# Attention and a folded butterfly network: two PSUM banks for dense tasks, two for layout A, layout B issued first

**Trace summary.** One profiled execution on the slowest core, in us unless ns is written; L12 is line 12 of the kernel. 1 busy time (PEld: TensorE's weight loads), 2 busy tenths in 40 slices (PEclk: granted clock), 3 DMA queues, 4 the chain that ended last, 5 costly groups with the idle time before them and its releaser, 6 DMA issues.

```text
span 779.5 us, 13348 instructions
## 1 busy us (share of the span) xinstructions
PE 696.5 (89%) x4240; PEld 416.5 (53%) x4240; DVE 564.1 (72%) x1044; ACT 457.3 (59%) x818; POOL 166.6 (21%) x115
## 2 busy tenths in 40 slices
PE   3379988989999999989999999999999999999986
PEld 2235444655556555655556555564555555654564
DVE  3889796678876888678866988677856988667522
ACT  2624666735765567736774567636764567646760
POOL 4030141111521032201511042202411051200130
PEclk9757887999999999999999999999999999999998
DMA  8330002410043002410152003410251004210100
GB/s 337 135 126 1 2 7 76 150 42 2 22 156 92 33 1 108 149 41 1 60 155 79 6 1 110 147 41 1 95 161 43 2 2 140 93 41 3 52 5 27
DMA packets 31332, 53.47 MB, mean 69 GB/s; under 512 B 2997, under 2 KB 16821, under 8 KB 30021
## 3 DMA queue, kind: packets, MB, share of 16 engines
q1 hardware_dynamic: 18864, 39.90, 15.0%
q10 hardware_dynamic: 12436, 13.17, 5.0%
HBM read 14.72 MB, written 4.19 MB: 24 GB/s over the span
## 4 chain that ended last, share of the span: by engine, by line
PE 56%; DVE 16%; ACT 9%; issue 9%; DMA 5%; SPq 3%; DVEq 1%; POOL 0%; ACTq 0%; POOLq 0%
PE banks L977 12%; PE banks L966 10%; PE banks L1053 10%; PE banks L1032 7%; PE banks L940 7%; DVE row_max L695 6%; PE banks L1044 5%; DMA stack<-shift 4%; ACT arena L543 2%; PE banks L955 2%; SPq L353 2%; ACT L550 1%; ACT arena L550 1%; ACT qk_raw L532 1%; ACT L543 1%
## 5 line engine op out<-in xcount | busy, mean ns | idle before, releaser
L543 ACT ACTIVATE arena<-banks 128x512 f32<-128x512 f32 x512 | 275.9, 598 | 164.9 <-PE banks L1044 163.2
L695 DVE TENSOR_REDUCE row_max<-banks 128x1 f32<-128x512 f32 x512 | 324.1, 677 | 46.4 <-PE banks L1032 45.1
L1032 PE MATMUL banks<-stack 48*128 48x512 f32 x512 | 157.5, 514 | 27.8 <-DVE row_max L695 16.2
L1053 PE MATMUL banks<-arena 128*32 128x512 f32 x1024 | 139.2, 616 | 0.0
L1044 PE MATMUL banks<-stack 50*128 50x512 f32 x512 | 128.2, 421 | 6.8 <-DMA stack<-shift 3.5
L1032 PEld LDWEIGHTS banks<-stack 48*128 48x128 f32 x512 | 62.9, 191 | 110.9 <-DVE row_max L695 51.5
L966 PEld LDWEIGHTS banks<-xT_now,w_up 128*128 128x128 f32 x768 | 97.3, 192 | 42.0 <-DVE shift L708 10.7
L966 PE MATMUL banks<-xT_now,w_up 128*128 128x256 f32 x768 | 110.5, 294 | 5.5 <-DVE shift L708 2.6
L977 PEld LDWEIGHTS banks<-w_down,g_parts 128*128 128x128 f32 x768 | 96.3, 196 | 28.3 <-issue 24.5
L977 PE MATMUL banks<-w_down,g_parts 128*128 128x256 f32 x768 | 102.6, 291 | 8.5 <-DVE g_parts L776 7.6
L517 ACT ACTIVATE arena<-banks,gelu_bias 128x256 f32<-128x256 f32 x128 | 53.7, 471 | 63.4 <-PE banks L966 63.4
(11 more groups left out here) (85 smaller groups left out, 562.1 us busy)
## 6 DMA issues: line engine op xcount, KB each, us to landing
stack<-qk_parts SPq DMA_DIRECT2D x128, 192.0 KB
xT_now<-xT SPq DMA_DIRECT2D x8, 1024.0 KB, 7.4
arena<-x_d ACTq DMA_DIRECT2D x8, 512.0 KB, 3.6
out_d<-arena ACTq DMA_DIRECT2D x16, 256.0 KB, 3.2
x_in<-x_d ACTq DMA_DIRECT2D x7, 512.0 KB, 7.1
stack<-shift SPq DMA_DIRECT2D x128, 4.0 KB
fold_b<-w_exp_b_d SPq DMA_DIRECT2D x1, 1028.0 KB, 12.1
con_a<-w_con_d ACTq DMA_DIRECT2D x1, 1024.0 KB, 4.8
```

Source lines behind the costliest of these rows:

```text
L543: nc.scalar.activation(probs[:, kb % 2, 2 * pair + parity, :], ring_b[:, u % RING_B, :], ACT.Exp, scale=SCALE).then_inc(exp_done, 1)
L695: nc.vector.reduce_max(row_max[:, g % 2, parity, pair, qb:qb + 1], ring_a[:, u % RING_A, :], AX.X).then_inc(max_done, 1)
L1032: nc.tensor.matmul(ring_a[:, u % RING_A, :], stack[r:r + PROD, g, 0, slot, qb * P:(qb + 1) * P], stack[r:r + PROD, g, 1, slot, :], start=T ...
L1053: mm = nc.tensor.matmul(ps_o[32 * i:32 * i + 2 * HD, :], v_ones[:, kb, head_of(g, i), :], probs[:, kb % 2, i, :], start=kb == 0, stop=kb = ...
```

**Timings so far.**

- median time of three runs: 773.5 us
- profiled execution, its own time: 781.43 us
- its span: 779.5 us
- granted TensorE clock, mean of the span: 0.95
- TensorE matmuls busy: 696.5 us, 89%
- VectorE busy: 564.1 us, 72%
- ScalarE busy: 457.3 us, 59%
- GpSimd busy: 166.6 us, 21%
- HBM traffic: 24 GB/s over the span

**Task.**

```python
xn = _layernorm(x)                                   # x: 8 x 512 x 256
q, k, v = (xn @ W.T + b, as 16 heads of 16)          # for each of Wq, Wk, Wv
q, k = _apply_rope(q, cos, sin), _apply_rope(k, cos, sin)
attn = softmax(q k^T / 4)                            # 512 x 512 per head
attention = (attn @ v) @ Wo.T + bo
h = xn @ W_exp + b_exp                               # 256 -> 1024
h = gelu(butterfly(h, up_weights) + up_bias)
ffn = butterfly(h, down_weights) @ W_con + b_con + down_bias
out = x + attention + ffn
```

**Patch.** Ring A has two banks instead of three, and the bank that comes free, number 6, is the second one for dense tasks; `BANK` says which tasks use it. A dense task waits only until the last task on its own bank has been emptied. Layout A runs 11 steps ahead instead of 12. In every step TensorE issues layout B ahead of layout A. Several dense tasks and pieces of work of the other engines are put into other steps.

```diff
--- before.py
+++ after.py
@@ -51,8 +51,8 @@
 STEPS = 32
 SLOT = STEPS // GROUPS
 UNITS = 2 * STEPS
-RING_A, RING_B = 3, 3
-LEAD = 12
+RING_A, RING_B = 2, 3
+LEAD = 11
 PROD = 3 * HD
 STACK = PROD + 2
 INNER = 7
@@ -65,22 +65,21 @@
 
 
 DENSE = {
-    1: [("v", 0)], 2: [("v", 1)], 3: [("up", 0)], 4: [("xT", 0)], 5: [("maxT", 1)], 6: [("xT", 1)],
-    7: [("qk", 0)], 8: [("qk", 1)], 9: [("up", 1)], 10: [("qk", 2)], 11: [("qk", 3)], 12: [("up", 2)],
-    13: [("maxT", 2)], 14: [("up", 3)], 15: [("out", 0), ("con", 0)], 16: [("out", 1), ("con", 1)],
-    17: [("con", 2)], 18: [("up", 4)], 19: [("con", 3)], 20: [("up", 5)], 21: [("maxT", 3)], 22: [("up", 6)],
-    23: [("up", 7)], 25: [("down", 0)], 26: [("down", 1)], 28: [("maxT", 4)], 30: [("down", 2)],
-    31: [("down", 3)]
+    1: [("v", 0)], 2: [("v", 1)], 4: [("up", 0)], 5: [("maxT", 1)], 6: [("xT", 0), ("xT", 1)], 7: [("qk", 0)],
+    8: [("qk", 1)], 9: [("up", 1)], 10: [("qk", 2)], 11: [("qk", 3)], 12: [("up", 2)], 13: [("maxT", 2)],
+    14: [("up", 3)], 15: [("out", 0), ("con", 0)], 16: [("out", 1), ("con", 1)], 17: [("con", 2)],
+    18: [("up", 4)], 19: [("con", 3)], 20: [("up", 5)], 21: [("maxT", 3)], 22: [("up", 6)], 23: [("up", 7)],
+    24: [("down", 0)], 26: [("down", 1)], 29: [("maxT", 4), ("down", 2)], 30: [("down", 3)]
 }
 
 
 PLACE = {
-    "leave": 1, "invert": 1, "x_in": 26, "stats": 1, "norm": 3, "rope": (8, 12),
-    "turn": (10, 14), "gelu": (15, 25), "heads": (15, 26), "tails": (19, 29), "out_turn": (22, 6), "store": 18, "x_again": 23
+    "leave": 1, "invert": 2, "x_in": 25, "stats": 1, "norm": 4, "rope": (8, 12),
+    "turn": (10, 14), "gelu": (15, 25), "heads": (15, 26), "tails": (19, 28), "out_turn": (20, 6), "store": 20, "x_again": 22
 }
-POOL_ORDER = ("norm3", "guess", "rope0", "norm0", "rope1", "hidden0", "norm1", "residual", "norm2", "hidden1")
-PE_ORDER = (("A", "B", "D"), ("A", "B", "V", "D"))
-BANK = {}
+POOL_ORDER = ("norm3", "guess", "rope0", "rope1", "norm0", "hidden0", "norm1", "residual", "norm2", "hidden1")
+PE_ORDER = (("B", "A", "D"), ("B", "A", "V", "D"))
+BANK = {("con", 1): 1, ("down", 2): 1, ("down", 3): 1, ("maxT", 1): 1, ("maxT", 3): 1, ("out", 1): 1, ("qk", 1): 1, ("qk", 3): 1, ("up", 1): 1, ("up", 3): 1, ("up", 4): 1, ("up", 5): 1, ("up", 7): 1, ("v", 0): 1, ("xT", 1): 1}
 FRONT = ("xT", "qk")
 FRONT_DENSE = 7
 LN_OPS, ROPE_DVE, ROPE_POOL = 17, 8, 4
```

**Forecast.** TensorE was taken to bound the kernel, so only its stalls could go: 773.5 - 14 - 1.3 + 5.4 + 3 = 766.6 us. The prediction was 767 us, range 752 to 783.

**Outcome.** Faster: a run takes 1.2% less time than it did.

The changed kernel takes 765.67 us (median of 20 runs, 763.64 to 772.91); the kernel before, run beside it, 775.91 us (median of 20, 769.31 to 781.17). The ratio is 0.988, with a 95% interval of 0.986 to 0.9901: about 9.3 us less. The profiled execution spans 765.3 us. The forecast was 767 us.

What follows compares the result with a forecast made beforehand.

Steps and rivals of the forecast that it cites:

- four terms: Parts of the forecast sum: dense bank waits -14 us, lead -1.3, smaller ring +5.4, shift rows +3.
- ring A from three banks to two: Layout A's wait for row maxima: one net maximum of 0.68 us more per batch, 8 x 0.68 = 5.4 us added.
- half a maximum that layout B first gives back: At layout A's row maxima: issuing layout B ahead returns half of the one extra maximum of 0.68 us.
- second dense bank: Dense tasks on TensorE: two alternating banks remove nearly all waits for the bank to be emptied, 14 us.
- the lead alone: Ahead of the batches: one unit less saves perhaps 1.3 us, two maxima of 677 ns each.
- layout B first: Layout B meets the shift rows' wait a third of a microsecond earlier at one or two places a batch: +3 us.
- strongest way to the other side: VectorE's side work delays needed maxima in three or four steps a batch: 21.8 us, total 783; slower by over 0.5%: 0.27.

**Why the sum came right and its terms did not.**

The measured time, 765.7 us against 775.9 (ratio 0.988), is what was forecast, 767 us. All four terms behind it were wrong in size, one of them in sign too, and they cancelled: the total came right by luck. In single steps the change is made of these, each the difference of two measured ratios times 775.9 us:

| step | forecast | measured |
|---|---|---|
| ring A from three banks to two | +5.4 us, net of half a maximum that layout B first gives back | +24 us |
| second dense bank, old placement | -14 us | -2 us, within the intervals |
| new placement and lead of 11 | -1.3 us, the lead alone | -20 us |
| layout B first | +3 us at the shift rows; its gain is in the first line | -11 us |
| sum | -7 us | -9.3 us |

The sizes hold for this order of the steps. On the new schedule with one dense bank, ring A with three banks instead of two gave no gain (821.4 against 815.4 us).

**The main cause of the gain** is the new order of work, in two parts: the new places of the dense and side tasks with the lead of 11 (796.7 to 776.9 us, with two banks for each and layout A first in both), and layout B ahead of layout A on top of them (776.9 to 765.7 us). It outweighs what the banks cost: with the banks alone changed the kernel took 796.7 us, ratio 1.0283. The banks are still no mere burden. The new placement puts two dense tasks into one step twice a batch, and with one dense bank it took 815.4 us. The second bank is worth almost nothing without the new placement, and 6% with it.

**What bounds the kernel.** The forecast said that TensorE bounds it and only its stalls can go. That held: in a window of 88 us, somewhat more than a batch, TensorE was busy for 82.8 us and is for 85.9 now, while a batch went from 86.2 us at full clock to 84.3. Over the profiled span its busy time went from 696.5 to 700.8 us and its idle time from 83.0 to 64.5.

**The dense waits: right in what they are, wrong in what they are worth alone.** About 11 us of them were in the list and all but 0.2 us went, as forecast. But in the old placement, with ring A at two banks, the second dense bank lowered the time by 0.24%, which the intervals cannot tell from nothing. TensorE then stood before the next wait: its wait for row maxima rose from 24.6 to 28.6 us, that for shift rows from 2.5 to 4.4. The step that failed was to subtract a wait from the sum without asking which wait stands behind it on the same engine. The Trainium skill, "TensorE: Matmul & The Clock Gate", Part 1, tells of a thin matmul kernel to which PSUM double-buffering gave no further gain (126.6 against 125.5 us). The run with the second bank in the old placement agrees, the one in the new placement shows the opposite.

**The smaller ring: the mechanism was right, the size four times too small.** The forecast priced it as one maximum of 0.68 us a batch, 5.4 us. With ring A cut to two banks and nothing else changed, the kernel took 799.9 us, ratio 1.0307 or 24 us more. A batch was 2.2 us longer, three maxima and not one: this is the term that was sized wrong. The forecast's strongest way to the other side came near in size: a late maximum in three or four steps of a batch, 21.8 us. Three things make it dear. Layout A's first matmul waits as well as its second: at the start of a batch, where two steps have no dense task between them, 2.65 us instead of 2.03. After such stretches the clock sometimes falls: twice in the profiled execution the next v task took 2.48 us instead of 1.70. And the smaller ring costs time before the first batch: with one dense bank and the new schedule, the first v starts at 65.21 us with three banks in ring A and at 67.79 with two, one profiled execution each.

**The placement: overlooked.** The forecast gave one term to the lead, 1.3 us, and none to the places, which it left unpriced. With two banks for each and layout A first, the new placement lowers TensorE's wait for row maxima from 28.6 to 19.0 us, that for shift rows from 4.4 to 0.4 and that for the tails of the gelu from 2.5 us to nothing, while the wait for exponentials rises from 1.2 to 7.3. The tails cost the kernel before 1.10 us in each repeated batch, 7.6 us over the span.

The shift rows are a matter of the DMA queues. In the old placement the reload of x for the sum at the end (512 KB) is issued at step 23, between the third and the fourth copy of the shift rows that layout B needs at step 24. From the timeline and the windows of the kernel before:

```profile
397.42 2.74 SPq L353 DMA_DIRECT2D stack<-shift  x4
...
399.37 0.41 ACTq L572 DMA_DIRECT2D arena<-x_d  x1
...
403.38 0.50 PE L1044 MATMUL banks<-stack 50*128 50x512 f32 x2 [0.53 <-DMA stack<-shift]
```

```profile
401.00:402.00 1.00, 1.00 (x10) 1.00 (x10) 0.00 (x0) 0.04 (x1) 0.00 (x0) 1.00 0.94 322
```

The DMA engines are busy for 0.94 of the microsecond in which the last copy (issued at 399.52 us) is on its way, and layout B waits until 403.38. The new placement issues the reload a step earlier, ahead of the copies, and layout B goes out at 393.92, 2.7 us after the last copy was issued, without a wait:

```profile
387.18 0.41 ACTq L571 DMA_DIRECT2D arena<-x_d  x1
...
389.17 2.73 SPq L352 DMA_DIRECT2D stack<-shift  x4
...
393.92 0.50 PE L1043 MATMUL banks<-stack 50*128 50x512 f32 x2
```

So it is in all eight batches of the two kernels with two banks for each and layout A first: the reload behind the first copies and a wait at step 24 in the old placement, the reload ahead of them and no wait there in the new one. No run moved the reload alone.

In these two kernels the periods at full clock are 87.3 and 85.4 us in the mean. Of the 2.95 us by which the mean period fell, about 1 us is thus time at the lower clock, which the old placement had in several batches and the new one in none of the inner ones. In one batch of each, of 87.2 and 85.4 us, it is 30.7 and 29.4 us from the last up task of a batch to the next v: 1.2 of the 1.8 us lie behind step 23. How the 20 us divide between the dense tasks, the side tasks, GpSimd's order and the lead was not tried by runs and stays open. The 1.3 us of the lead were not seen: the first v starts at 68.67 us with the old placement and the lead of 12, and at 68.34 with the new one and the lead of 11.

**Layout B first: taken for half a maximum of slack and a small loss at the shift rows, it was a gain of 11 us in the new placement.** With the new placement layout A's wait for maxima falls from 19.0 to 10.5 us, layout B's for exponentials rises from 7.3 to 14.9 us. With the old placement and two banks for each, the order gave no gain (ratio 1.0331 against 1.0283). What the order does to the pairs is the same in both: the two matmuls of a layout in one step use different rows of the array and run side by side, 0.34 us for both from the pair's start to the next layout's, and with layout B first fewer of them are torn apart by a wait for one bank (131 of 512 instead of 225 in the new placement, 122 instead of 191 in the old). In the new placement TensorE's busy time falls with that, from 707.3 to 700.8 us. In the old one it rises from 712.1 to 724.6, at a lower mean clock (0.944 against 0.955), and the wait for shift rows grows from 4.4 to 7.8 us; in the new one that wait is 1.0 us. So whole pairs are the likely source of the gain and not a shown one, and why the order pays only in the new placement stays open, with the clock and the shift rows as what the traces show against it in the old.

**What to carry to other kernels.**

A bank moved from a ring to another task is priced from both sides at the point where the engine stands next: a wait that goes is worth only what the wait behind it leaves, and a ring that shrinks can cost one consumer's operation at several places of a batch, not at one: 2.2 us a batch here in place of 0.68. Placement, order and banks of a static schedule should be forecast and tried together: here the banks alone gave 1.028, the new schedule on the old banks 1.058, and both 0.988. When a sum comes right, take it apart all the same.

**What the runs showed of the hardware.**

The granted clock fell behind short stalls, but not behind each of them. In the changed kernel with one dense bank, the windows ahead of the doubled transposes show a granted clock of 1.00. In the window of the 1.5 us stall it is 0.78, a mix of the two levels 2.4 and 1.2 GHz, in the next 0.88, and then 1.00 again. Behind a stall of 1.12 us a down task took 4.62 instead of 3.12 us in two of the six inner batches, with a granted clock of 0.66 and 0.67 over 5 us; in the other four the stall was the same, the clock stayed at 1.00 and the task took 3.12 to 3.14 us. In the kernel before, a down task behind a stall of 1.1 us took 3.1 us in all seven cases. So the length of the stall alone does not tell whether the clock falls. The two places with their stalls cost 5.3 us a batch in the mean, 2.6 us of it the stalls themselves and most of the rest slower matmuls. The Trainium skill, "TensorE: Matmul & The Clock Gate", Part 1, says that the gate is set by how busy the array has been recently, with 1.2 and 2.4 GHz as its two levels. The trace agrees in that the falls shown here come with stalls.

The list of waits is a poor measure of what a ring costs. With the smaller ring alone, the wait for row maxima grew by 8.4 us in the list (16.2 to 24.6), while the busy time of layout A grew by 18.9 us (157.5 to 176.4) for the same 512 matmuls and TensorE's by 14.3 us (696.5 to 710.8). The two matmuls of a whole pair are busy at the same time, those of a torn pair one after the other, so that tearing is booked as busy time and not as a wait.

A copy of 4 KB took longer beside a 512 KB reload. The last copy of the shift rows, issued just behind the reload of x, kept layout B waiting until 3.9 us after its issue. With the reload ahead of all four copies it had landed 2.7 us after, at the latest.
